# Edge layers as array tiles, and a third lane of source rows picked by matrix products

## The chip, the cores and the metric

The kernel runs on one core of a Trainium2 chip. The metric is the device time of one execution in microseconds (us), the median of the runs shown. TensorE (PE in the profile, PEld its weight loads) multiplies, VectorE is DVE, ScalarE is ACT, GpSimd is POOL, and SyncE is SP. DMAs are issued from the queues of SP, ACT and POOL.

## The reference

A graph of 12500 nodes with 32 features and 400000 edges, sorted by destination, goes through four layers, each followed by a residual sum and a layer norm: attention over the edges, three rounds of mean propagation, a judging layer, and three rounds of normalized propagation. The change lies in the judging layer:

```python
e_feat = jnp.concatenate([x[rol], x[col], edge_attr], axis=-1)   # rol: source, col: destination
h = jax.nn.relu(e_feat @ W1 + b1)      # W1: 96 x 64
v = h @ W2 + b2                        # W2: 64 x 32
x_cand = jax.ops.segment_max(v, col, num_segments=num_nodes)
return jnp.maximum(x_cand, x)
```

## The kernel before

Stages run one after the other, each a block with a program per engine: constants and slots, attention with counting (`attend_and_count`), propagation, judging (`judge_edges`, then `finish_judging`), propagation again. In attention and in judging POOL gathers the rows of the edges' sources from a table in DRAM, one indirect DMA for 128 rows: 3136 of them in attention (L208), 2752 in judging (L1693).

`judge_edges` splits the edges into four quarters, one for each 32 partitions. A step takes 512 edges of each quarter (`CHUNK`), so 2048 edges as 128 partitions x 16 lanes; there are 196 steps, two turns of four written out, then a loop of four steps a pass, then a last turn. The steps use rings of four buffers for rows, and two for what is turned and multiplied. Every engine has its own order, and semaphores tie them:

- SP loads destination rows, attribute rows, the row of keys for three steps ahead (`load_row`), and for each even step the flags `keep` and `neg` of two steps (`load_flags`). The flags' buffers are free again when `held` and `topped` have counted the steps that used them.
- POOL (`gather`) brings 14 lanes of source rows a step (all 16 in the first turn), once `src_turned` has counted the step that last used the ring's slot.
- TensorE does `lift` of step j, `pick` of step j + 2, `send` of step j - 1. `lift` multiplies attributes, destinations and sources (L1777) with block-diagonal weights of 128 x 128, in two halves of the hidden features, so that four quarters of 32 features are done by one product. `send` is the second layer (L1786), again block-diagonal. `pick` makes the other two lanes of source rows: the low ten bits of a source (partition and one of eight columns) become one-hots, `low_hot`, that multiply the node table split into three bfloat16 parts, 24 products a lane (L1800).
- VectorE does `front` of step j (turn the attributes, L1832, and destinations, L1834; scan the destinations along, L1837, which needs the flags; turn the sources, L1843), `select` of step j + 1 (L1849, L1855: of 13 candidates, the one that the high bits name), `top` of step j - 2 (scan of the maxima, L1867; turn back, L1872) and `make_hot` of step j + 3 (eight compares, L1859).
- ScalarE rectifies the hidden features (L1922), lists the next sources and stores the maxima.

Matrices and rows are float32, the picks bfloat16.

Of the kernel before, what the change touches and what calls it, by code (L numbers as in the profile page):

```python
# [18 lines left out]
P = 128  # L19
N_NODES, N_EDGES, FEAT, HID = 12500, 400000, 32, 64  # L20
# [1530 lines left out]
def judge_edges(nc, sb, sem, pb, D, S):  # L1551

    ROWS, HALVES, PARTS = 16, 2, 3
    RING = 4
    PICKED_LANES, LOW, SPLITS = 2, 8, 3
# [4 lines left out]
    KEY_STEPS = 9  # L1560
# [22 lines left out]
    KEY_COLS = PICKS // 4  # L1583
# [4 lines left out]
    low_rows = sb("low_rows", [KEY_COLS, 4 * P], f16)  # L1588
# [3 lines left out]
    x_by_key = x_split[:].rearrange("p (h k) c f -> p h k c f", k=LOW)  # L1592
# [23 lines left out]
    WEIGHTS = 16 * GROUPS * (PARTS + 2)  # L1616
# [66 lines left out]
    with nc.Block() as block:  # L1683
# [21 lines left out]
        def _(sp):  # L1705
            sp.wait_ge(begun, 1)
            for q in range(GROUPS):
                rows = slice(q * FEAT, (q + 1) * FEAT)
                for part in range(PARTS):
                    sp.dma_start(w1[rows, part, :, rows],  # L1710
                                 D.W1[part * FEAT:(part + 1) * FEAT, :].rearrange("f (h j) -> f h j", h=HALVES)).then_inc(w_loaded, 16)
                sp.dma_start(w2[rows, :, rows], D.W2[:, :].rearrange("(h j) f -> j h f", h=HALVES)).then_inc(w_loaded, 16)
                sp.dma_start(b1[rows, :], D.b1[:].rearrange("(h j) -> j h", h=HALVES),
                             allow_slow_non_contiguous=True).then_inc(w_loaded, 16)
# [53 lines left out]
        def _(pe):  # L1768
            def lift(it, u):
# [5 lines left out]
                for half in range(HALVES):  # L1775
                    for part, feat in ((2, attr_feat), (1, dst_feat), (0, src_feat)):
                        last = nc.tensor.matmul(p_hid[:, u % 2, half], w1[:, part, half], feat[:, u % 2],  # L1777
                                                start=(part == 2), stop=(part == 0))
                last.then_inc(lifted, 1)

            def send(it, u):
# [3 lines left out]
                for half in range(HALVES):  # L1785
                    last = nc.tensor.matmul(p_msg[:], w2[:, half], hidden[:, u % 2, half],  # L1786
# [381 lines left out]
```

## Time and profile before

| | us |
|---|---|
| median of 3 runs | 11616.55 |
| lowest, highest | 11612.95, 11633.19 |
| profiled execution: span from first to last instruction | 16186.7 |
| busy in it: PE, PEld | 10104.5, 7448.8 |
| busy in it: DVE, ACT, POOL | 8145.2, 4961.3, 7022.6 |
| its stretches of attention, judging | 340 to 6600, 8640 to 14240 |

The profiled execution is one execution, recorded instruction by instruction. For it the span alone is recorded, with no time around it. Its span is 4570.2 us longer than the median of the runs without a profile, so its waits have to be read with care. Busy times are sums over instructions; TensorE's are pipelined, so its busy time is not a measure of its work.

### The profile page before, as it was taken

What the parts mean: (1) busy time and instruction counts of PE and PEld (TensorE: products, weight loads), DVE (VectorE), ACT (ScalarE), POOL (GpSimd) and SP (SyncE); (2) the same over time, 40 slices, a digit from 0 to 9 for tenths busy, and PEclk for the clock granted to TensorE, in tenths of its full rate; (3) what the DMA queues carried; (4) which work ended last, traced back from release to release, by engine and by line L of the source; (5) the groups of instructions that cost most, each with busy time, mean ns of one, the idle gap of its engine ahead of it and who ended that gap; (6) DMA issues with size and microseconds to landing.
All of it is one profiled execution on the core that took longest, in us unless ns stands there. A gap on an engine that the chain in (4) does not pass through costs nothing. (4 is left out here: it accounts for less than half of the span.)

```text
span 16186.7 us, 282603 instructions
## 1 busy us (share of the span) xinstructions
PE 10104.5 (62%) x108602; PEld 7448.8 (46%) x108602; DVE 8145.2 (50%) x11319; ACT 4961.3 (31%) x9502; POOL 7022.6 (43%) x6941
## 2 busy tenths in 40 slices
PE   2444444444444444399995676666676676659999
PEld 2333333333333333399993333333333333349999
DVE  4454454545444544577783333333333333368778
ACT  1333333333333333366661000000000000026666
POOL 5444444444444444322265444444444444433223
PEclk8555555555555555599997777777777777779999
DMA  4222222222222222399993111111111111149998
GB/s 85 69 69 67 69 69 68 72 66 70 68 69 69 71 67 69 111 355 348 345 348 79 47 47 47 47 47 47 47 47 47 47 47 47 47 162 352 343 343 328
DMA packets 959125, 1957.99 MB, mean 121 GB/s; under 512 B 315235, under 2 KB 556857, under 8 KB 958641
## 3 DMA queue, kind: packets, MB, share of 16 engines
q1 hardware_dynamic: 592057, 1673.80, 28.2%
q0 software_dynamic: 223488, 179.16, 6.1%
q10 hardware_dynamic: 143480, 103.76, 2.3%
q8 instruction: 56, 0.92, 0.0%
q14 instruction: 44, 0.36, 0.0%
HBM read 1577.86 MB, written 381.48 MB: 121 GB/s over the span
## 5 line engine op out<-in xcount | busy, mean ns | idle before, releaser
L208 POOL DMA_INDIRECT edge_rows<-table,edge_list x3136 | 2965.8, 946 | 3308.9 <-ACT edge_list L874 2334.9
L1693 POOL DMA_INDIRECT judge_edges_src_rows<-table,judge_ring x2752 | 2605.0, 947 | 2968.4 <-DVE judge_edges_src_feat L1843 2158.3
L759 PE MATMUL attend_and_count_counts<-attend_and_count_hot_hi,attend_and_count_hot_lo 128*128 128x98 bf16 x15680 | 1588.8, 278 | 1709.3 <-ACT attend_and_count_stage L886 1028.7
L786 DVE TENSOR_TENSOR attend_and_count_hot_hi<-attend_and_count_p_ramp,attend_and_count_key_hi 128x3136 bf16<-128x3136 bf16 x490 | 872.4, 1780 | 2700.7 <-ACT attend_and_count_key_lo L855 1962.5
L759 PEld LDWEIGHTS attend_and_count_counts<-attend_and_count_hot_hi,attend_and_count_hot_lo 128*128 128x128 bf16 x15680 | 1201.9, 132 | 2097.8 <-ACT attend_and_count_stage L886 1207.6
L1542 POOL DMA_INDIRECT x_sb<-slot_sums,last_slot x588 | 918.0, 1561 | 2510.7 <-DMA slot_sums<-propagate_norm_whole 1239.0
L886 ACT CAST attend_and_count_stage<-attend_and_count_counts 128x392 uint8<-128x392 f32 x3920 | 1603.1, 521 | 884.5 <-remote 660.0
L1922 ACT ACTIVATE judge_edges_hidden<-judge_edges_p_hid,judge_edges_b 128x512 f32<-128x512 f32 x392 | 247.8, 683 | 5150.2 <-PE judge_edges_p_hid L1777 3851.2
L1800 PE MATMUL judge_edges_p_pick<-judge_edges_x_split,judge_edges_low_hot 128*128 128x384 bf16 (+1 forms) x9216 | 1621.1, 334 | 209.9 <-issue 166.9
L1849 DVE SCALAR_TENSOR_TENSOR judge_edges_chosen<-ramp_lo,judge_edges_src_high,judge_edges_p_pick 128x416 f32<-128x416 bf16 x384 | 224.5, 625 | 2986.5 <-remote 2981.1
L1800 PEld LDWEIGHTS judge_edges_p_pick<-judge_edges_x_split,judge_edges_low_hot 128*128 128x128 bf16 x9216 | 906.5, 99 | 974.8 <-issue 321.9
L1278 PE MATMUL propagate_mean_p_dense<-split,propagate_mean_part 128*128 128x96 bf16 x24304 | 1110.5, 207 | 238.5 <-ACT propagate_mean_part L1170 186.2
L1278 PE MATMUL propagate_norm_p_dense<-split,propagate_norm_part 128*128 128x96 bf16 x24304 | 1106.4, 207 | 217.9 <-ACT propagate_norm_part L1170 186.3
L747 PE MATMUL attend_and_count_p_back<-ident,attend_and_count_num 128*128 128x128 f32 x392 | 137.6, 454 | 1766.4 <-issue 1185.0
L1278 PEld LDWEIGHTS propagate_mean_p_dense<-split,propagate_mean_part 128*128 128x128 f16 x24304 | 1078.1, 99 | 260.5 <-ACT propagate_mean_part L1170 187.0
L1278 PEld LDWEIGHTS propagate_norm_p_dense<-split,propagate_norm_part 128*128 128x128 f16 x24304 | 1076.5, 99 | 239.2 <-ACT propagate_norm_part L1170 189.0
L1777 PE MATMUL judge_edges_p_hid<-judge_edges_attr_feat,judge_edges_w 128*128 128x512 f32 x784 | 675.7, 920 | 756.1 <-DVE judge_edges_src_feat L1843 425.8
L786 DVE TENSOR_TENSOR attend_and_count_hot_lo<-attend_and_count_p_ramp,attend_and_count_key_lo 128x4096 bf16<-128x4096 bf16 x490 | 1117.7, 2281 | 0.0
L1170 ACT CAST propagate_norm_part<-propagate_norm_raw 128x1536 uint16<-128x1536 uint8 x744 | 1057.9, 1471 | 102.0 <-ACT propagate_norm_whole L1204 46.6
L1170 ACT CAST propagate_mean_part<-propagate_mean_raw 128x1536 uint16<-128x1536 uint8 x744 | 1058.1, 1471 | 95.7 <-ACT propagate_mean_whole L1204 46.7
L747 PEld LDWEIGHTS attend_and_count_p_back<-ident,attend_and_count_num 128*128 128x128 f32 x392 | 62.1, 207 | 1783.4 <-issue 1196.7
L900 ACT COPY attend_and_count_out<-attend_and_count_p_back 128x256 f32<-128x256 f32 x196 | 73.4, 375 | 2502.7 <-remote 2236.7
(301 smaller groups left out, 16525.1 us busy)
## 6 DMA issues: line engine op xcount, KB each, us to landing
propagate_mean_raw<-matrix SPq DMA_DIRECT2D x372, 1568.0 KB
propagate_norm_raw<-matrix SPq DMA_DIRECT2D x372, 1568.0 KB
matrix<-attend_and_count_stage SPq DMA_DIRECT2D x245, 784.0 KB
scan<-attend_and_count_out SPq DMA_DIRECT2D x196, 272.0 KB
edge_rows<-table,edge_list POOLq DMA_INDIRECT x3136
inject<-attend_and_count_zeros SPq DMA_DIRECT2D x49, 1024.0 KB
judge_edges_dst_rows<-inject SPq DMA_DIRECT2D x195, 256.0 KB
judge_edges_attr_rows<-in_edge_attr_dram SPq DMA_DIRECT2D x195, 256.0 KB
```

The source lines that it names most:

```text
L208: nc.gpsimd.indirect_dma_start(out=S.edge_rows[:, u, g, j, :], out_offset=None, in_=D.table0[:, :], in_offset=rows_of(S.edge_list[:, u, g, ...
L759: last = nc.tensor.matmul(counts[:, bank, NH * k:NH * k + NH], hot_lo[:, u, slot, :], hot_hi[:, u, slot, :], start=True, stop=True)
L786: nc.vector.tensor_tensor(hots[:, u].rearrange("p v (h t) -> p v h t", t=2), ramp.rearrange("p (h t) -> p h t", t=2).unsqueeze(1).to_broad ...
L886: nc.scalar.copy(stage[:, w, :, at:at + SLOTS_B], counts[:, r % BANKS, 0:SLOTS_B * NH].rearrange("p (v h) -> p h v", h=NH)).then_inc(stage ...
L1170: last = nc.scalar.copy(counts_as_bits(u % 2, side)[:, s], raw[:, u, s, side.start * PAIR:side.stop * PAIR].rearrange("p (h w t) -> p h t ...
L1278: last = nc.tensor.matmul(p_dense[:, u, 0:3 * FEAT], part[:, u % 2, h].rearrange("p t w -> p (t w)").bitcast(f16), x[:, h].rearrange("p c ...
L1542: nc.gpsimd.indirect_dma_start(out=S.x[:, h, :], out_offset=None, in_=D.slot_sums[0:j * BLOCK, :], in_offset=rows_of(S.last_slot[:, h:h + ...
L1693: nc.gpsimd.indirect_dma_start(out=src_rows[:, u, lane, :], out_offset=None, in_=D.table2[:, :], in_offset=rows_of(ring[:, u, lane:lane + ...
L1777: last = nc.tensor.matmul(p_hid[:, u % 2, half], w1[:, part, half], feat[:, u % 2], start=(part == 2), stop=(part == 0))
L1800: last = nc.tensor.matmul(p_pick[:, lane, 0:many * FEAT], low_hot[:, u % 2, k, lane * P:lane * P + P], x_by_key[:, 0:many, k, c, :], start ...
L1849: last = nc.vector.scalar_tensor_tensor(chosen[:, lane], S.ramp_lo[:, 0:HIGH].unsqueeze(1).to_broadcast([P, FEAT, HIGH]), src_high[:, stre ...
L1922: last = nc.scalar.activation(hidden[:, u % 2, half], p_hid[:, u % 2, half], ACT.Relu, bias=b1[:, half:half + 1])
```

## The change

`lift` no longer uses block-diagonal weights. The weights of each part, 32 x 64, stand once on each quarter's partitions, and each quarter is a product of its own, 32 partitions deep, with its own PSUM bank; even steps write partitions 0 to 63, odd ones 64 to 127. `send` is four products, 64 deep and 32 wide, one per quarter, into the quarter's 32 partitions of one bank. ScalarE rectifies all four quarters in one instruction. TensorE picks three lanes of a step and POOL gathers 13; the wait ahead of `send` moves to before the last lane's picks. The turned destinations lie in SBUF, no longer in PSUM; the table's three parts lie in a tile of the propagation (`S.split`); the eight compares of a step are one.

```diff
-    PICKED_LANES, LOW, SPLITS = 2, 8, 3
+    PICKED_LANES, LOW, SPLITS = 3, 8, 3
-    KEY_STEPS = 9
+    KEY_STEPS, KEY_PARTS = 10, 6
...
-    hidden = sb("hidden2", [P, 2, HALVES, CHUNK], f32)
+    hidden = sb("hidden2", [P, GROUPS, CHUNK], f32)
-    w1 = sb("w1_2", [P, PARTS, HALVES, P], f32)
-    w2 = sb("w2_2", [P, HALVES, P], f32)
-    b1 = sb("b1_2", [P, HALVES], f32)
-    p_hid = pb("p_hid", [P, 2, HALVES, CHUNK], f32)
+    w1 = sb("w1_2", [P, PARTS, HID], f32)
+    w2 = sb("w2_2", [P, FEAT], f32)
+    b1 = sb("b1_2", [P, 1], f32)
+    p_hid = pb("p_hid", [P, GROUPS, CHUNK], f32)
-    firsts = pb("p_firsts", [P, CHUNK], f32)
+    firsts = sb("firsts2", [P, CHUNK], f32)
+    low_id = sb("low_id", [P, LOW, 2], f16)
-    x_split = sb("x_split", [P, HIGH * LOW, SPLITS, FEAT], bf16)
+    def rows_of_quarter(q):
+        return slice(q * FEAT, (q + 1) * FEAT)
+    def rows_of_step(u):
+        return slice(u % 2 * HID, (u % 2 + 1) * HID)
...
-                for half in range(HALVES):
-                    for part, feat in ((2, attr_feat), (1, dst_feat), (0, src_feat)):
-                        last = nc.tensor.matmul(p_hid[:, u % 2, half], w1[:, part, half], feat[:, u % 2],
+                for part, feat in ((2, attr_feat), (1, dst_feat), (0, src_feat)):
+                    for q in range(GROUPS):
+                        last = nc.tensor.matmul(p_hid[rows_of_step(u), q], w1[rows_of_quarter(q), part], feat[rows_of_quarter(q), u % 2],
                                                 start=(part == 2), stop=(part == 0))
...
-            def send(it, u):
+            def await_send(it, u):
                 here = it * RING + u
                 pe.wait_ge(rectified, here + 1)
                 await_count(pe, topped, here)
-                for half in range(HALVES):
-                    last = nc.tensor.matmul(p_msg[:], w2[:, half], hidden[:, u % 2, half],
-                                            start=(half == 0), stop=(half == HALVES - 1))
+            def send(it, u):
+                for q in range(GROUPS):
+                    last = nc.tensor.matmul(p_msg[rows_of_quarter(q), :], w2[rows_of_step(u), :], hidden[rows_of_step(u), q],
+                                            start=True, stop=True)
...
                 for lane in range(PICKED_LANES):
+                    if lane == PICKED_LANES - 1:
+                        between()
...
-            nc.vector.memset(w1[:], 0.0)
-            nc.vector.memset(w2[:], 0.0)
...
-                for k in range(LOW):
-                    last = nc.vector.tensor_scalar(low_hot[:, u % 2, k, :], low_row[:, u], S.node_id[:, k:k + 1], None, ALU.is_equal)
-                last.then_inc(hotted, 1)
+                many = PICKED_LANES * P // 2
+                nc.vector.tensor_tensor(low_hot[:, u % 2].rearrange("p k (e t) -> p k e t", t=2),
+                                        low_row[:, u].rearrange("p (e t) -> p e t", t=2).unsqueeze(1).to_broadcast([P, LOW, many, 2]),
+                                        low_id[:].unsqueeze(2).to_broadcast([P, LOW, many, 2]), ALU.is_equal).then_inc(hotted, 1)
...
-                for half in range(HALVES):
-                    last = nc.scalar.activation(hidden[:, u % 2, half], p_hid[:, u % 2, half], ACT.Relu, bias=b1[:, half:half + 1])
-                last.then_inc(rectified, 1)
+                rows = rows_of_step(u)
+                nc.scalar.activation(hidden[rows], p_hid[rows], ACT.Relu, bias=b1[rows, :]).then_inc(rectified, 1)
```

## Rows read from the trace of the kernel before

**Rows 1.** Busy time by stage: PE, PEld, DVE, ACT, POOL, clock, DMA share, GB/s.

```profile
340.00:6600.00 6260.00, 2747.17 (x21024) 2344.07 (x21024) 3117.25 (x2561) 2371.09 (x6481) 2951.72 (x3125) 0.55 0.23 69
6800.00:8570.00 1770.00, 1680.37 (x37198) 1650.28 (x37198) 1382.62 (x2434) 1113.60 (x1137) 603.01 (x378) 0.99 0.93 346
8640.00:14240.00 5600.00, 3863.74 (x12345) 1695.69 (x12344) 1874.21 (x3280) 274.46 (x581) 2574.28 (x2725) 0.75 0.17 46
```

**Rows 2.** Gather groups: count, busy us, mean ns, idle before and its releasers.

```profile
L208 POOL DMA_INDIRECT edge_rows<-table,edge_list x3136 | 2965.8, 946 | 3308.9 <-ACT edge_list L874 2334.9 <-issue 948.9 <-DMA table<-re_slots_and_nodes_table 25.1
L1693 POOL DMA_INDIRECT judge_edges_src_rows<-table,judge_ring x2752 | 2605.0, 947 | 2968.4 <-DVE judge_edges_src_feat L1843 2158.3 <-issue 809.8 <-ACT judge_ring L1915 0.3
```

**Rows 3.** Busy time in three stretches of one pair of judging steps.

```profile
11015.00:11033.00 18.00, 11.95 (x57) 6.21 (x56) 10.34 (x19) 1.47 (x3) 0.00 (x0) 0.97 0.18 63
11033.00:11047.00 14.00, 14.00 (x58) 6.96 (x58) 9.03 (x16) 1.36 (x3) 10.48 (x12) 0.90 0.30 90
11047.00:11070.00 23.00, 9.15 (x12) 2.59 (x11) 0.00 (x0) 0.00 (x0) 15.95 (x17) 0.63 0.08 13
```

**Rows 4.** TensorE in order of time, a stretch with gaps: start, us, instruction.

```profile
11114.92 1.01 PE L1777 MATMUL judge_edges_p_hid<-judge_edges_dst_feat,judge_edges_w 128*128 128x512 f32 x1 [1.51 <-issue]
11117.01 1.01 PE L1777 MATMUL judge_edges_p_hid<-judge_edges_dst_feat,judge_edges_w 128*128 128x512 f32 x1 [1.08 <-issue]
```

**Rows 5.** TensorE in order of time, a stretch without gaps.

```profile
11076.68 8.13 PE L1800 MATMUL judge_edges_p_pick<-judge_edges_x_split,judge_edges_low_hot 128*128 128x416 bf16 x48
11084.65 1.88 PE L1786 MATMUL judge_edges_p_msg<-judge_edges_hidden,judge_edges_w 128*128 128x512 f32 x4
11090.17 1.89 PE L1777 MATMUL judge_edges_p_hid<-judge_edges_attr_feat,judge_edges_w 128*128 128x512 f32 x2 [3.65 <-DVE judge_edges_src_feat L1843]
...
11094.52 1.02 PE L1777 MATMUL judge_edges_p_hid<-judge_edges_attr_feat,judge_edges_w 128*128 128x512 f32 x2
...
11096.24 1.02 PE L1777 MATMUL judge_edges_p_hid<-judge_edges_src_feat,judge_edges_w 128*128 128x512 f32 x2
11097.10 8.25 PE L1800 MATMUL judge_edges_p_pick<-judge_edges_x_split,judge_edges_low_hot 128*128 128x416 bf16 x48
```

**Rows 6.** VectorE in order of time, around the wait for flags.

```profile
11017.82 1.27 DVE L1867 TENSOR_TENSOR_SCAN judge_edges_best<-judge_edges_neg,judge_edges_best,judge_edges_p_msg 128x512 f32<-128x512 bf16 x1
...
11020.16 1.61 DVE L1859 TENSOR_SCALAR judge_edges_low_hot<-judge_edges_low_row,node_id 128x256 bf16<-128x256 f16 x8
...
11030.20 1.28 DVE L1837 TENSOR_TENSOR_SCAN judge_edges_dst_feat<-judge_edges_keep,judge_edges_dst_feat,judge_edges_p_firsts 128x512 f32<-128x512 bf16 x1 [6.87 <-DMA judge_edges_neg<-neg_flags]
11031.39 1.01 DVE L1843 STREAM_TRANSPOSE judge_edges_src_feat<-judge_edges_src_rows 128x512 f32<-128x512 f32 x1
11032.26 1.13 DVE L1849 SCALAR_TENSOR_TENSOR judge_edges_chosen<-ramp_lo,judge_edges_src_high,judge_edges_p_pick 128x416 f32<-128x416 bf16 x2
11033.43 1.02 DVE L1855 TENSOR_REDUCE judge_edges_src_rows<-judge_edges_chosen 128x64 f32<-128x832 f32 x1
```

**Rows 7.** The SP queue at the same place.

```profile
11020.02 0.56 SPq L1751 DMA_DIRECT2D judge_edges_neg<-neg_flags  x1
```

**Rows 8.** Groups of the judging stage and their nearest rows, shapes kept apart.

```profile
L786 DVE TENSOR_TENSOR attend_and_count_hot_hi<-attend_and_count_p_ramp,attend_and_count_key_hi 128x3136 bf16<-128x3136 bf16 x490 | 872.4, 1780 | 2700.7 <-ACT attend_and_count_key_lo L855 1962.5
...
L1777 PE MATMUL judge_edges_p_hid<-judge_edges_attr_feat,judge_edges_w 128*128 128x512 f32 x784 | 675.7, 920 | 756.1 <-DVE judge_edges_src_feat L1843 425.8 <-issue 330.0
...
L1859 DVE TENSOR_SCALAR judge_edges_low_hot<-judge_edges_low_row,node_id 128x256 bf16<-128x256 f16 x1536 | 315.7, 287 | 0.0
...
L1922 ACT ACTIVATE judge_edges_hidden<-judge_edges_p_hid,judge_edges_b 128x512 f32<-128x512 f32 x392 | 247.8, 683 | 5150.2 <-PE judge_edges_p_hid L1777 3851.2 <-issue 1279.6 <-remote 19.4
...
L1849 DVE SCALAR_TENSOR_TENSOR judge_edges_chosen<-ramp_lo,judge_edges_src_high,judge_edges_p_pick 128x416 f32<-128x416 bf16 x384 | 224.5, 625 | 2986.5 <-remote 2981.1 <-PE judge_edges_p_pick L1800 5.4
...
L1832 DVE STREAM_TRANSPOSE judge_edges_attr_feat<-judge_edges_attr_rows 128x512 f32<-128x512 f32 x196 | 202.7, 1034 | 0.7 <-DMA judge_edges_low_row<-pick_rows 0.6
...
L1834 DVE STREAM_TRANSPOSE judge_edges_p_firsts<-judge_edges_dst_rows 128x512 f32<-128x512 f32 x196 | 144.9, 739 | 0.0
```

**Rows 9.** VectorE at the start of judging.

```profile
8596.72 0.70 DVE L1822 MEMSET judge_edges_w<- 128x768 f32 x1 [14.65 <-PEq L1183]
```

More of the change, by code:

```diff
@@ L1551, in judge_edges @@
 def judge_edges(nc, sb, sem, pb, D, S):
-    ROWS, HALVES, PARTS = 16, 2, 3
+    ROWS, PARTS = 16, 3
     RING = 4
-    PICKED_LANES, LOW, SPLITS = 2, 8, 3
+    PICKED_LANES, LOW, SPLITS = 3, 8, 3
     HIGH = -(-NH // LOW)
@@ L1615, in judge_edges @@
     hotted, picked, selected = (sem(f"judge_pick_{what}") for what in ("one_hots_made", "rows_multiplied", "rows_selected"))
-    WEIGHTS = 16 * GROUPS * (PARTS + 2)
+    WEIGHTS = 16 * (GROUPS * PARTS + 2 * 2)
+    def rows_of_quarter(q):
+        return slice(q * FEAT, (q + 1) * FEAT)
+    def rows_of_step(u):
+        return slice(u % 2 * HID, (u % 2 + 1) * HID)
     def of_quarters(tile):
@@ L1707, in _ @@
             for q in range(GROUPS):
-                rows = slice(q * FEAT, (q + 1) * FEAT)
                 for part in range(PARTS):
[L1710 to L1714, printed above, removed]
+                    sp.dma_start(w1[rows_of_quarter(q), part, :], D.W1[part * FEAT:(part + 1) * FEAT, :]).then_inc(w_loaded, 16)
+            for u in range(2):
+                sp.dma_start(w2[rows_of_step(u), :], D.W2[:, :]).then_inc(w_loaded, 16)
+                sp.dma_start(b1[rows_of_step(u), :], D.b1[:].unsqueeze(1), allow_slow_non_contiguous=True).then_inc(w_loaded, 16)
             def load(it, u):
@@ L1800, in pick @@
                             last = nc.tensor.matmul(p_pick[:, lane, 0:many * FEAT], low_hot[:, u % 2, k, lane * P:lane * P + P],
-                                                    x_by_key[:, 0:many, k, c, :], start=(n + c == 0), stop=(n == LOW - 1 and c == SPLITS - 1))
+                                                    S.split[:, k::LOW, c, :], start=(n + c == 0), stop=(n == LOW - 1 and c == SPLITS - 1))
                 last.then_inc(picked, 1)
             def one(it, u):
+                sends = not (isinstance(it, int) and it + u == 0)
+                ready = (lambda: await_send(*before(it, u, 1))) if sends else (lambda: None)
                 lift(it, u)
                 if is_picked(*ahead(it, u, 2)):
-                    pick(*ahead(it, u, 2))
-                if not (isinstance(it, int) and it + u == 0):
+                    pick(*ahead(it, u, 2), between=ready)
+                else:
+                    ready()
+                if sends:
                     send(*before(it, u, 1))
             pe.wait_ge(keyed, 2)
-            for part in range(4):
-                last = nc.tensor.transpose(p_pick[0:KEY_COLS, 0, part * P:part * P + P],
+            for part in range(KEY_PARTS):
+                last = nc.tensor.transpose(p_pick[0:KEY_COLS, part // 3, part % 3 * P:part % 3 * P + P],
                                            src_low[:, part * KEY_COLS:part * KEY_COLS + KEY_COLS], S.ident[:])
@@ L1817, in _ @@
             over_steps(pe, one)
+            await_send(TURNS - 1, RING - 1)
             send(TURNS - 1, RING - 1)
@@ L1895, in _ @@
             link(nc.vector.tensor_copy(src_high[:], src_high_i[:].rearrange("p k l -> p (k l)")))
-            x_part = [x_split[:, 0:NH, c, :] for c in range(SPLITS)]
+            link(nc.vector.tensor_copy(low_id[:], S.node_id[:, 0:LOW].unsqueeze(2).to_broadcast([P, LOW, 2])))
+            x_part = [S.split[:, :, c, :] for c in range(SPLITS)]
             link(nc.vector.tensor_copy(x_part[0], S.x[:]))
@@ L1952, in _ @@
             act.wait_ge(keys_turned, 1)
-            nc.scalar.copy(low_rows[:], p_pick[0:KEY_COLS, 0, :]).then_inc(keys_kept, 1)
+            nc.scalar.copy(low_rows[:].rearrange("c (b a) -> c b a", b=2), p_pick[0:KEY_COLS, 0:2, 0:3 * P]).then_inc(keys_kept, 1)
             act.wait_ge(keys_kept, 1)
@@ L2062, in graph_layers @@
     D.slot_sums = dram("slot_sums", [SLOTS, FEAT], f32)
-    D.pick_rows = dram("pick_rows", [E_PAD // 8], f16)
+    D.pick_rows = dram("pick_rows", [E_PAD // 16 * 3], f16)
     with ExitStack() as whole:
```

7 lines of the change are left out of this document (3 added, 4 removed).

## The prediction

> **What bounds the kernel now.** I read the time by stages first, then who waits in the two stages that take most of it, then two consecutive steps of the judging stage instruction by instruction. The profiled span is 16186.7 us and the median of the runs is 11616.55 us, so the first question is which waits exist only under the profile. [rows 1] shows attention (6260 us) and judging (5600 us) at granted clocks of 0.55 and 0.75, while propagation runs 37198 matmuls in 1770 us at 0.99. [rows 2] shows that POOL, which issues the row gathers of attention and judging, sat idle for 2334.9 us waiting for ScalarE's list of attention and for 2158.3 us waiting for VectorE's turned source rows in judging. Take both out: 16186.7 - 2334.9 - 2158.3 = 11693.5 us, 0.7% above the median. That is the reading I build on: in the timed runs POOL hardly waits in either stage, and the gathers set their length. In the profile POOL waits because TensorE falls behind: in one pair of steps TensorE got 57 and 58 matmul records into 18 and 14 us, and then 12 into 23 us [rows 3]; in that last stretch matmuls of 1.01 us start 2.1 us apart with nothing to wait for but "issue" [rows 4]. Propagation has ten times as many records per microsecond without such gaps, so I take the gaps for a cost of being profiled beside gathers, and count them in no term below.
>
> A gather costs (2605.0 + 809.8) / 2752 = 1.241 us, busy plus the pause behind it [rows 2]. A step has 14 of them: 17.37 us, for 192 of the 196 steps. Beside that, a step before costs TensorE 12 records of the first layer at 0.43 us (the six from 11094.52 to 11097.10 take 2.58 us) = 5.2, 48 picks in 7.97 (11076.68 to 11084.65), and 1.88 for the second layer: 15.0 us [rows 5]. VectorE has some 10.6 us of work [rows 6, 8]. So POOL is the longest by 2.3 us a step.
>
> There is one more chain, over two steps, and it matters for the change. The flags of a pair of steps are loaded into buffers that the scan of the maxima (L1867) has just left. The scan ends at 11019.09, the second flag load is issued at 11020.02 [rows 7], and the scan over destinations that needs it starts at 11030.20 [rows 6]: 11.1 us. Then scan and turned sources, 2.2 us to 11032.40; first layer, 6.9 us with its slow start after the idle time (11090.17 to 11097.10) [rows 5]; picks 8.2; selection 2.1; scan of the maxima 1.3. Sum 31.8 us for two steps, against POOL's 34.7. It is hidden by 2.9 us a pair.
>
> **The change, part by part.**
>
> *The third lane.* 192 gathers leave POOL: 192 x 1.241 = -238 us; 13 a step are 16.13 us, 32.3 a pair. TensorE gets 24 more picks a step: 72 x 7.97 / 48 = 11.96, with the end of the last some 12.2 us [rows 5], so +4.0. The selection on VectorE grows from two products (0.625 us each [rows 8]) and a sum of 1.02 us [rows 6] to three products and a sum half as long again: 3.3 us with the hand-over, +1.1. The key row that SP loads grows from 64 to 96 KB a step; it is wanted three steps later, a ring of four covers it, cost nothing; without cover it would queue the next step's rows, and 48 us of lead would have to be used up first.
>
> *The layers as array tiles.* Twelve full-array records of the first layer become 24: each float32 product is two records (784 for 392 calls of one operand [rows 8]), now for four quarters and three parts, no longer for two halves. The second layer goes from 4 records to 8. No row shows two tiles in the array at once, so I bound this from both sides. If the four tiles share the time, there are 6 and 2 slots of 0.43 us: 2.6 and 0.9, with ends 2.8 and 1.1 (now 5.2 and 1.9). If nothing overlaps, 24 and 8 slots: 10.3 and 3.4. I take the sharing end for the likeliest case: the four tiles read different partitions, lie on different rows (or columns) of the array and write different banks (or partitions), so their data give none a reason to wait; only the order of issue could, which is the second rival. The Trainium skill, "TensorE: Matmul & The Clock Gate", Part 3 (measured speedup), gives 3.07 for four row tiles of 512 columns; by that the first layer would be an estimated 24 x 0.43 / 3.07 = 3.4 us rather than 2.6.
>
> *One rectification.* ScalarE's two passes of 0.683 us over 512 columns become one over 2048 columns on 64 partitions: at the rate of the old pass, 2.7 us [rows 8]. It runs under the 12.2 us of picks; if that cover went, the second layer would start 1.4 us later. The wait for it moves ahead of the last lane: 24 picks queue behind it. By then 8 us of picks have passed and rectification and scan were started a step earlier: nothing.
>
> *One compare.* Eight compares (1.61 us together [rows 6]; 8 x 0.287 by [rows 8]) become one over 3072 elements; the nearest row is attention's compare of 3136, 1.78 us, so 1.75. Destinations now turn into SBUF, as the attributes do: 1.03 for 0.74 us, under the flags' 11.1 us. VectorE sums to about 12 us of 16: hidden.
>
> *The opening.* A 0.70 us memset [rows 9] and a smaller one go, 16 weight loads stand for 20, two transposes and a copy are added, each once: within 5 us either way, taken as 0.
>
> *The sum.* The chain over two steps becomes 11.1 + 2.2 + 3.3 (selection, longer than the first layer's 2.8, and picks wait for it) + 12.2 + 3.3 + 1.3 = 33.4 us. TensorE has 2 x 16.1 = 32.2, POOL 32.3. So the flag chain passes POOL and becomes the bound: 16.7 us a step for 17.37. Gain 0.67 x 192 = 129 us: in the profile's terms 11694 - 129 = 11565 with POOL's waits out, against the median 11617 - 129 = **11490 us**. If the flags land faster, the floor is the gathers: 11617 - 238 = 11379.
>
> **The rivals.**
>
> *Tiles in pairs: slower.* The two records of one product use the same rows of the array, so the second can't start before the first has streamed. If matmuls start only in program order, tile 2's first record waits for tile 1's second, and only neighbours overlap: 12 + 1 slots for the first layer, 4 + 1 for the second: 5.6 + 12.2 + 2.2 = 20.0 us a step, longer than POOL and the flag chain both. That is 2.6 x 192 = +500 us: 12,115 us. It decides from the point where the two layers take more than 17.37 - 12.2 = 5.2 us together. For it: the two records of one operand stand behind each other in every row of the first layer [rows 5]. Against it: no row shows that another tile's record couldn't pass. The same page of the Trainium skill, Part 3 (what overlaps and what doesn't), states the rule: matmuls start and end strictly in program order, only weight loads are pulled ahead. By that rule this rival comes true; the trace agrees in so far as its records of one operand are strictly one behind the other, but has no tiles.
>
> *Nothing overlaps.* 10.3 + 12.2 + 3.4 = 25.9 us a step, +8.5 x 192 = +1640: 13,250 us. Against it: it would need four tiles on different rows to lock each other out.
>
> *No change.* The gathers go, but the flag chain takes all of it back. From 33.4 to 34.7 us it needs 1.3 us a pair: a first layer at half clock does it (a slot is 0.85 us after the idle 3.65 us, [rows 5]), or flags landing in 12.4 us. 11,595 to 11,640 us. For it: the flags were waited for in the profile [rows 6]. Against it: TensorE idles only some 1.2 us a pair, less than now.
>
> *The gathers were not the bound.* Then 11693.5 would meet the median by chance, and the time could move by nothing but TensorE's longer step. I count it under "no change".
>
> **How the numbers follow.** Sharing tiles, 11,365 to 11,595: 0.54. No change, 0.10. Pairs, 11,990 to 12,200 (layers of 7.1 to 8.2 us): 0.30. No overlap: 0.06. The predicted time is that of the first; its own range is 11,365 to 11,595. The range to hold 8 in 10 must reach into the pairs: 11,365 to 12,130. A change below 0.2% (23 us) can't be told from none here. Faster 0.54, the same 0.09, slower 0.37.
>
> **What the profile after would show.** Right: 2560 gathers at 1.24 us; in a stretch without gaps, the 24 first-layer records of a step within 3 us, four starting close together; 72 picks in 12 us; flag waits still ended by the flag load. Wrong: first-layer records of neighbouring quarters a full 0.43 us apart (pairs), 5.6 us a step, and POOL waiting for turned sources even where TensorE has no gaps. The profiled span itself may rise, since TensorE issues 104 records a step for 64; it is not my forecast. I am wrong above all if issue order holds the tiles apart.

## The result, and the profile after

The changed kernel takes 11655.51 us (median of 6 runs, 11637.21 to 11670.51) against 11623.55 for the kernel before (6 runs): a ratio of 1.0027, 95% interval 1.0016 to 1.0037. It is slower by 32 us, where 11490 was forecast. Its profiled execution took 11637.21 us with a span of 11635.2, so this trace is not stretched. The trace of before was; I therefore profiled the kernel before once more (below, "before again": span 11646.3, time 11647.99), and compare with that trace.

The gathers of judging, in the columns of [rows 2], first after:

```profile
L1700 POOL DMA_INDIRECT judge_edges_src_rows<-table,judge_ring x2560 | 2690.1, 1051 | 780.1 <-issue 778.9 <-ACT judge_ring L1929 1.2
```

and before again:

```profile
L1693 POOL DMA_INDIRECT judge_edges_src_rows<-table,judge_ring x2752 | 2616.4, 951 | 839.0 <-issue 821.0 <-ACT judge_ring L1915 14.9 <-DVE judge_edges_src_feat L1843 3.1
```

POOL waits for nobody in either kernel: its idle time is the pause of 0.3 us behind each gather, to whomever the view puts it down. So the gathers set the length of judging in both. But 192 gathers fewer take more time: 2690.1 + 780.1 = 3470.2 us against 2616.4 + 839.0 = 3455.4. (The stage is 14.8 us longer between these two executions, and their spans even differ by 11 us the other way; the 32 us are the difference of the medians. The profiled execution of after is the fastest of its six, and that of before again lies 24 us above the median of before.) A gather costs 1.356 us after, 1.256 before: 13 a step are 17.62 us, 14 were 17.58. The fastest kernel below, in which nothing lengthens a gather, brings the same 2560 in 2420.9 + 780.2 = 3201.1 us. So 269.1 us have been added to the gathers of the changed kernel.

Where they sit is seen in the order of time, VectorE beside POOL (after; start, duration, instruction):

```profile
8000.72 0.94 POOL L1700 DMA_INDIRECT judge_edges_src_rows<-table,judge_ring  x1 [0.30 <-issue]
8001.09 1.71 DVE L1871 TENSOR_TENSOR judge_edges_low_hot<-judge_edges_low_row,judge_edges_low_id 128x3072 bf16<-128x3072 f16 x1
8001.97 1.65 POOL L1700 DMA_INDIRECT judge_edges_src_rows<-table,judge_ring  x1 [0.31 <-issue]
8002.72 1.03 DVE L1844 STREAM_TRANSPOSE judge_edges_attr_feat<-judge_edges_attr_rows 128x512 f32<-128x512 f32 x1
8003.61 1.00 DVE L1846 STREAM_TRANSPOSE judge_edges_firsts<-judge_edges_dst_rows 128x512 f32<-128x512 f32 x1
8003.92 0.95 POOL L1700 DMA_INDIRECT judge_edges_src_rows<-table,judge_ring  x1 [0.30 <-issue]
8004.64 1.28 DVE L1849 TENSOR_TENSOR_SCAN judge_edges_dst_feat<-judge_edges_keep,judge_edges_dst_feat,judge_edges_firsts 128x512 f32<-128x512 bf16 x1
8005.17 1.51 POOL L1700 DMA_INDIRECT judge_edges_src_rows<-table,judge_ring  x1 [0.30 <-issue]
8006.98 0.94 POOL L1700 DMA_INDIRECT judge_edges_src_rows<-table,judge_ring  x1 [0.30 <-issue]
...
8016.72 1.73 DVE L1871 TENSOR_TENSOR judge_edges_low_hot<-judge_edges_low_row,judge_edges_low_id 128x3072 bf16<-128x3072 f16 x1
8016.97 2.30 POOL L1700 DMA_INDIRECT judge_edges_src_rows<-table,judge_ring  x1 [0.30 <-issue]
```

and the same two places before again:

```profile
8006.08 1.28 DVE L1837 TENSOR_TENSOR_SCAN judge_edges_dst_feat<-judge_edges_keep,judge_edges_dst_feat,judge_edges_p_firsts 128x512 f32<-128x512 bf16 x1 [6.20 <-DMA judge_edges_neg<-neg_flags]
8006.56 0.94 POOL L1693 DMA_INDIRECT judge_edges_src_rows<-table,judge_ring  x1 [0.30 <-issue]
...
8014.83 1.62 DVE L1859 TENSOR_SCALAR judge_edges_low_hot<-judge_edges_low_row,node_id 128x256 bf16<-128x256 f16 x8
8015.31 0.97 POOL L1693 DMA_INDIRECT judge_edges_src_rows<-table,judge_ring  x1 [0.30 <-issue]
```

A gather takes 0.94 us, but the one that starts under the one compare takes 1.65 or 2.30, and the one under the scan over destinations 1.51. Both long ones under a compare end 0.82 us after the compare's own end (8003.62 against 8002.80, 8019.27 against 8018.45). That holds for the whole stage: 192 gathers, one per compare, end 0.82 us after it (0.81 to 0.82 for the middle 80%) and exceed 0.944 us by 196.8 us in all; 165 under the scan end 0.75 us after it and exceed by 72.6 us. Together that is 269.4 us, all of the 269.1. A gather that began before the compare, as at 8000.72, is not lengthened, nor is one under a transpose. Before again, no gather under the scan is lengthened; 117 that start under the eight compares are, but by 8.7 us in all.

The rest of the change, TensorE in order of time (after):

```profile
8010.99 1.06 PE L1793 MATMUL judge_edges_p_msg<-judge_edges_hidden,judge_edges_w 64*32 64x512 f32 x8
8011.98 1.09 PE L1782 MATMUL judge_edges_p_hid<-judge_edges_attr_feat,judge_edges_w 32*64 32x512 f32 x8
8012.89 1.04 PE L1782 MATMUL judge_edges_p_hid<-judge_edges_dst_feat,judge_edges_w 32*64 32x512 f32 x8
8013.75 1.04 PE L1782 MATMUL judge_edges_p_hid<-judge_edges_src_feat,judge_edges_w 32*64 32x512 f32 x8
8014.72 12.11 PE L1809 MATMUL judge_edges_p_pick<-split,judge_edges_low_hot 128*128 128x416 bf16 x72
```

Against [rows 5], the first layer took 8014.72 - 8011.98 = 2.74 us for 5.2, the second 0.99 for 1.9. Cut to narrower windows the same view splits the eight records of the first line:

```profile
8011.98 0.66 PE L1782 MATMUL judge_edges_p_hid<-judge_edges_attr_feat,judge_edges_w 32*64 32x512 f32 x4
8012.46 0.61 PE L1782 MATMUL judge_edges_p_hid<-judge_edges_attr_feat,judge_edges_w 32*64 32x512 f32 x4
```

Four records run beside each other in 0.66 us, and the other four follow 0.48 us later: the four tiles share the time.

VectorE's and ScalarE's groups that answer to [rows 8] (after: line, count, busy, mean ns):

```profile
L1871 DVE TENSOR_TENSOR judge_edges_low_hot<-judge_edges_low_row,judge_edges_low_id 128x3072 bf16<-128x3072 f16 x192 | 330.1, 1719 | 0.0
L1936 ACT ACTIVATE judge_edges_hidden<-judge_edges_p_hid,judge_edges_b 64x2048 f32<-64x2048 f32 x196 | 384.7, 1963 | 1131.7 <-PE judge_edges_p_hid L1782 1131.7
L1849 DVE TENSOR_TENSOR_SCAN judge_edges_dst_feat<-judge_edges_keep,judge_edges_dst_feat,judge_edges_firsts 128x512 f32<-128x512 bf16 x196 | 251.8, 1285 | 682.1 <-DMA judge_edges_neg<-neg_flags 678.2
L1846 DVE STREAM_TRANSPOSE judge_edges_firsts<-judge_edges_dst_rows 128x512 f32<-128x512 f32 x196 | 197.1, 1005 | 0.0
```

VectorE's two changed instructions cost it what was forecast: compare 1.72 us (1.75 forecast), destinations 1.00 (1.03). What was not forecast is what they cost POOL.

### The profile page after: what moved, and what is told of

It is laid out like the page before. It is cut to its first block and busy times, and to the rows that moved or that the text cites. A ratio compares the mean times of both kernels' runs of the same rounds, so it can differ in the third digit from the quotient of the medians.

```text
span 11635.2 us, 296734 instructions
## 1 busy us (share of the span) xinstructions
PE 9339.7 (80%) x116348; PEld 7314.3 (63%) x116348; DVE 8396.3 (72%) x10166; ACT 5081.8 (44%) x9306; POOL 7155.9 (62%) x6749
## 5 line engine op out<-in xcount | busy, mean ns | idle before, releaser
L1700 POOL DMA_INDIRECT judge_edges_src_rows<-table,judge_ring x2560 | 2690.1, 1051 | 780.1 <-issue 778.9
L1809 PE MATMUL judge_edges_p_pick<-split,judge_edges_low_hot 128*128 128x384 bf16 (+1 forms) x13824 | 2327.1, 330 | 7.3 <-DVE judge_edges_src_rows L1867 4.4
L1809 PEld LDWEIGHTS judge_edges_p_pick<-split,judge_edges_low_hot 128*128 128x128 bf16 x13824 | 1337.2, 98 | 1095.4 <-issue 124.6
L886 ACT CAST attend_and_count_stage<-attend_and_count_counts 128x392 uint8<-128x392 f32 x3920 | 1567.5, 517 | 158.7 <-PE attend_and_count_counts L759 158.4
L786 DVE TENSOR_TENSOR attend_and_count_hot_hi<-attend_and_count_p_ramp,attend_and_count_key_hi 128x3136 bf16<-128x3136 bf16 x490 | 872.3, 1780 | 855.3 <-ACT attend_and_count_key_lo L855 855.0
L786 DVE TENSOR_TENSOR attend_and_count_hot_lo<-attend_and_count_p_ramp,attend_and_count_key_lo 128x4096 bf16<-128x4096 bf16 x490 | 1117.2, 2280 | 0.0
L1936 ACT ACTIVATE judge_edges_hidden<-judge_edges_p_hid,judge_edges_b 64x2048 f32<-64x2048 f32 x196 | 384.7, 1963 | 1131.7 <-PE judge_edges_p_hid L1782 1131.7
L1929 ACT COPY judge_ring<-spare 128x16 int32 (+1 forms) x192 | 39.1, 204 | 1901.8 <-DMA judge_edges_src_rows<-table,judge_ring 1901.3
L1849 DVE TENSOR_TENSOR_SCAN judge_edges_dst_feat<-judge_edges_keep,judge_edges_dst_feat,judge_edges_firsts 128x512 f32<-128x512 bf16 x196 | 251.8, 1285 | 682.1 <-DMA judge_edges_neg<-neg_flags 678.2
L1180 DVE TENSOR_SCALAR propagate_norm_part<-propagate_norm_raw 128x4736 uint16<-128x4736 uint16 x372 | 530.0, 1425 | 62.4 <-issue 28.0
L1180 DVE TENSOR_SCALAR propagate_mean_part<-propagate_mean_raw 128x4736 uint16<-128x4736 uint16 x372 | 524.5, 1410 | 57.9 <-issue 24.2
L1278 PE MATMUL propagate_norm_p_dense<-spare,propagate_norm_part 128*128 128x96 bf16 x12152 | 546.8, 207 | 19.0 <-ACT propagate_norm_part L1170 9.5
```

Of the source, the lines that this page charges most:

```text
L786: nc.vector.tensor_tensor(hots[:, u].rearrange("p v (h t) -> p v h t", t=2), ramp.rearrange("p (h t) -> p h t", t=2).unsqueeze(1).to_broad ...
L886: nc.scalar.copy(stage[:, w, :, at:at + SLOTS_B], counts[:, r % BANKS, 0:SLOTS_B * NH].rearrange("p (v h) -> p h v", h=NH)).then_inc(stage ...
L1180: nc.vector.tensor_scalar(bits[:, :, :, 0], pairs_of, 255, None, ALU.bitwise_and)
L1278: last = nc.tensor.matmul(p_dense[:, u, 0:3 * FEAT], part[:, u % 2, h].rearrange("p t w -> p (t w)").bitcast(f16), x[:, h].rearrange("p c ...
L1700: nc.gpsimd.indirect_dma_start(out=src_rows[:, u, lane, :], out_offset=None, in_=D.table2[:, :], in_offset=rows_of(ring[:, u, lane:lane + ...
L1809: last = nc.tensor.matmul(p_pick[:, lane, 0:many * FEAT], low_hot[:, u % 2, k, lane * P:lane * P + P], S.split[:, k::LOW, c, :], start=(n ...
```

## The experiments

My theory, formed on the records above: a VectorE instruction that reads both inputs from SBUF keeps POOL's next gather waiting until it ends. Before, the node numbers were a scalar per partition and the destinations lay in PSUM, so neither instruction was of that kind; the change made both so. Rivals: the tiles or the third lane slow the gathers (more DMA, more PSUM traffic); the flag chain of the forecast is the bound and the longer gathers are hidden under it; or the lanes gain nothing anyway.

**Eight compares again**, the rest of the change kept.

```diff
-                many = PICKED_LANES * P // 2
-                nc.vector.tensor_tensor(low_hot[:, u % 2].rearrange("p k (e t) -> p k e t", t=2),
-                                        low_row[:, u].rearrange("p (e t) -> p e t", t=2).unsqueeze(1).to_broadcast([P, LOW, many, 2]),
-                                        low_id[:].unsqueeze(2).to_broadcast([P, LOW, many, 2]), ALU.is_equal).then_inc(hotted, 1)
+                for k in range(LOW):
+                    last = nc.vector.tensor_scalar(low_hot[:, u % 2, k, :], low_row[:, u], S.node_id[:, k:k + 1], None, ALU.is_equal)
+                last.then_inc(hotted, 1)
```

> The changed kernel with the eight single-input compares of before (now over 384 elements) in place of the one compare of two SBUF inputs. In the changed kernel a gather takes 1.355 us for 1.241 before, and the gathers that run longer than 0.944 us lie under the one compare (197 us in all) or under the scan of the destinations (73 us). Theory 'two SBUF inputs hold POOL up': the 197 us go, gathers fall to about 1.28 us, and the time to 11655 - 197 = 11458, or to about 11480 where the flag chain (16.7 us a step) then binds. Rival 'three lanes slow the gathers' (more traffic of key rows and products): gathers stay at 1.35 us, time 11655 within 25. Rival 'VectorE's work': eight compares take longer than one, so the time would rise.

Its gathers, in the columns of [rows 2]:

```profile
L1700 POOL DMA_INDIRECT judge_edges_src_rows<-table,judge_ring x2560 | 2496.5, 975 | 824.0 <-issue 812.4 <-ACT judge_ring L1928 10.4 <-DVE judge_edges_src_feat L1855 1.2
```

11532.57 us, ratio 0.9924 (0.991 to 0.9937). One edit of the compare alone turns the change from a loss to a gain: 123 us. The gathers fall from 2690.1 to 2496.5 us busy; those under the scan still exceed by 60.3 us, those under the eight compares by 15.7. It is 50 to 75 us above what I expected. The gathers no longer bind alone: POOL pauses 48 times for more than 0.5 us, up to 2.8 us, which it never does after. That it is the flag chain which then holds it is likely by the later runs, but no run shows it for this kernel.

**The kernel before with the one compare** (two lanes, full-array layers).

```diff
+    low_id = sb("low_id", [P, LOW, 2], f16)
...
-                for k in range(LOW):
-                    last = nc.vector.tensor_scalar(low_hot[:, u % 2, k, :], low_row[:, u], S.node_id[:, k:k + 1], None, ALU.is_equal)
-                last.then_inc(hotted, 1)
+                many = PICKED_LANES * P // 2
+                nc.vector.tensor_tensor(low_hot[:, u % 2].rearrange("p k (e t) -> p k e t", t=2),
+                                        low_row[:, u].rearrange("p (e t) -> p e t", t=2).unsqueeze(1).to_broadcast([P, LOW, many, 2]),
+                                        low_id[:].unsqueeze(2).to_broadcast([P, LOW, many, 2]), ALU.is_equal).then_inc(hotted, 1)
```

> The kernel before (14 gathers a step, full-array layers) with the one compare of the change, over two lanes. Theory 'two SBUF inputs hold POOL up': the compare of 2048 elements takes some 1.2 us and holds a gather up by about 0.6 of that, as the 1.73 us one does (1.03 us each): 0.7 x 192 = +130 us, 11755. Rival 'three lanes slow the gathers': no change, 11624 within 25. Rival 'cheaper on VectorE': no change or a little faster.

Its gathers in the same columns:

```profile
L1694 POOL DMA_INDIRECT judge_edges_src_rows<-table,judge_ring x2752 | 2685.4, 976 | 838.7 <-issue 811.9 <-ACT judge_ring L1918 24.7 <-DVE judge_edges_src_feat L1844 2.1
```

11697.40 us, 1.0066 (1.0053 to 1.008): +75 us with neither tiles nor a third lane, so neither is needed to hold the gathers. 187 gathers are held, by 83.7 us in all. I expected +130: this compare takes 1.18 us for 1.72, and a gather is held 0.45 us by it, not 0.7, since it waits only for what is left of the compare when it starts.

**The kernel before with destinations in SBUF**, and nothing else.

```diff
-    firsts = pb("p_firsts", [P, CHUNK], f32)
+    firsts = sb("firsts2", [P, CHUNK], f32)
```

> The kernel before with the turned destinations in SBUF, no longer in PSUM, and nothing else. Theory 'two SBUF inputs hold POOL up': the scan over destinations now has both inputs in SBUF; in the changed kernel it held 165 gathers up by 73 us, so +60 to +80 us, about 11695. Rival 'only the compare matters': 11624 within 25.

11691.39 us, 1.0059 (1.0045 to 1.0073): +69 us, as expected. 142 gathers are held under the scan, by 64.7 us in all; their group is at 2675.4 us busy, 972 ns mean.

**The change with both operands in PSUM**: node numbers and destinations there; to make room, the hidden features take two banks on 128 partitions, which also makes the rectification 128x1024 and lets the first layer of a step start only when the step before it has been rectified.

```diff
-    hidden = sb("hidden2", [P, GROUPS, CHUNK], f32)
+    hidden = sb("hidden2", [P, 2, GROUPS // 2, CHUNK], f32)
...
-    p_hid = pb("p_hid", [P, GROUPS, CHUNK], f32)
+    p_hid = pb("p_hid", [P, GROUPS // 2, CHUNK], f32)
-    firsts = sb("firsts2", [P, CHUNK], f32)
+    firsts = pb("p_firsts", [P, CHUNK], f32)
...
+    p_low_id = pb("p_low_id", [P, CHUNK], f32)[:, 0:LOW]
+    low_id = p_low_id.bitcast(f16).rearrange("p (k t) -> p k t", t=2)
...
-                await_count(pe, rectified, here - 1)
+                await_count(pe, rectified, here)
...
```

> The changed kernel with the compare's node numbers and the turned destinations in PSUM, for which the hidden features use two banks on all 128 partitions in place of four banks on 64. One compare, three lanes, array tiles stay. Theory 'two SBUF inputs hold POOL up': gathers fall to 1.24 us, 13 a step are 16.1 us; by the gathers alone 11655 - 274 = 11381, by the flag chain (16.7 us a step) about 11480; so 11380 to 11490, with the flag wait on VectorE's path. Rival 'three lanes slow the gathers': 11655 within 25.

The same places of this kernel in order of time:

```profile
8011.51 1.71 DVE L1873 TENSOR_TENSOR judge_edges_low_hot<-judge_edges_low_row,judge_edges_p_low_id 128x3072 bf16<-128x3072 f16 x1
8011.98 0.94 POOL L1702 DMA_INDIRECT judge_edges_src_rows<-table,judge_ring  x1 [0.30 <-issue]
...
8014.47 0.94 POOL L1702 DMA_INDIRECT judge_edges_src_rows<-table,judge_ring  x1 [0.30 <-issue]
8014.81 1.28 DVE L1851 TENSOR_TENSOR_SCAN judge_edges_dst_feat<-judge_edges_keep,judge_edges_dst_feat,judge_edges_p_firsts 128x512 f32<-128x512 bf16 x1
8015.72 0.94 POOL L1702 DMA_INDIRECT judge_edges_src_rows<-table,judge_ring  x1 [0.30 <-issue]
```

its gathers, in the columns of [rows 2]:

```profile
L1702 POOL DMA_INDIRECT judge_edges_src_rows<-table,judge_ring x2560 | 2420.5, 946 | 861.1 <-issue 860.2 <-ACT judge_ring L1932 0.6 <-DVE judge_edges_src_feat L1857 0.3
```

and one of its waits (who, for what: us in total, times, longest):

```profile
DVE judge_edges_dst_feat L1851 <- DMA judge_edges_neg<-neg_flags: 696.6, 97, 8.6
```

11499.94 us, 0.9893 (0.9878 to 0.9908), 10 us above the expected range. The compare is as long as in the changed kernel (1.71 us) and a gather begins under it in the same way, yet takes 0.94 us; no gather is held by either instruction, and the mean is 946 ns. In the two instructions themselves only the place of one operand differs. POOL now pauses 67 times for more than 0.5 us, up to 3.0 us, so something else binds beside the gathers. The scan's 97 waits for flags do not say what: it has 97 in the changed kernel too (678.2 us), and 96 before again (613.1 us), where they are hidden. The next run shows that it is the chain of flags. From the first gather to the last the stage takes (9522.94 - 6242.57) / 196 = 16.74 us a step, 33.5 a pair; the forecast's chain was 33.4.

**The flags loaded apart**, on that kernel, and alone on the changed one.

```diff
-            def load_flags(it, b):
+            def load_flags(it, b, flags, kept, used, ready):
...
-                await_count(sp, held, freed)
-                await_count(sp, topped, freed)
+                await_count(sp, used, freed)
...
-                    load_flags(it, u // 2)
+                    load_flags(it, u // 2, keep, D.keep, held, flagged)
+                else:
+                    load_flags(it, u // 2, neg, D.neg, topped, neg_loaded)
...
+                dve.wait_ge(neg_loaded[u // 2], it * 16 + 16)
```

> The kernel with compare and scan reading PSUM (11500 us), and in it the flags loaded apart: keep as soon as the scan of the destinations has left its buffer, neg, which only the scan of the maxima needs, one step later. Theory 'the flag chain binds once the gathers run free': the wait of VectorE for flags (697 us) goes, 13 gathers of 1.245 us are 16.2 us a step, time 11420 to 11460. Rival 'TensorE and the selection bind' (15.7 us and hand-overs): the flag wait turns into a wait for picks and the time stays at 11500 within 15.

The gathers of the kernel with both edits, in the same columns:

```profile
L1703 POOL DMA_INDIRECT judge_edges_src_rows<-table,judge_ring x2560 | 2420.9, 946 | 780.2 <-issue 779.2 <-ACT judge_ring L1934 0.6 <-DVE judge_edges_src_feat L1858 0.3
```

11377.16 us, 0.9785 (0.9772 to 0.9798), the fastest of this study. The wait for flags is gone, POOL pauses at most 0.3 us again, a gather costs 1.250 us, and the stage is 16.33 us a step. The time is 43 us below what I expected here. It meets the forecast's floor, the gathers alone at 11379, partly by luck: against the 11626.87 us of before in the same series the gain is 250 us, not 238, and some 9 us of that are what the eight compares of before cost its gathers.

> The changed kernel with the flags loaded apart and nothing else; compare and scan still read two SBUF inputs. Theory 'the held-up gathers bind the changed kernel': 11655 within 25, the flag wait turns into a wait for gathered rows. Rival 'the flag chain ate the gain', as forecast: the chain's 11 us go and the time falls by 100 us or more.

11683.32 us, 1.0051 (1.0035 to 1.0066): without the flags' wait the changed kernel becomes 28 us slower, not faster. The chain of flags was not its bound, although the scan waited 678.2 us for them. The scan, no longer late, now starts beside a gather every time: it holds 196 of them by 111.3 us, for 165 by 72.6 (+38.7), the compare about the same (194.9).

**Full-array layers with three lanes** (and eight compares): what the tiles are worth.

```diff
-                for part, feat in ((2, attr_feat), (1, dst_feat), (0, src_feat)):
-                    for q in range(GROUPS):
-                        last = nc.tensor.matmul(p_hid[rows_of_step(u), q], w1[rows_of_quarter(q), part], feat[rows_of_quarter(q), u % 2],
-                                                start=(part == 2), stop=(part == 0))
+                for half in range(HALVES):
+                    for part, feat in ((2, attr_feat), (1, dst_feat), (0, src_feat)):
+                        last = nc.tensor.matmul(p_hid[:, u % 2, half], w1[:, part, half], feat[:, u % 2],
+                                                start=(part == 2), stop=(part == 0))
...
```

> Three lanes with eight compares (11533 us), but the two layers as the full-array products of before. Theory 'the tiles give TensorE the room for the third lane': TensorE needs 5.2 + 12.2 + 1.9 = 19.3 us a step for some 17.0 now, so +2.5 x 192 = +480, about 12010, and POOL waits for turned sources. Rival 'tiles bring nothing': 11533 within 30.

TensorE of this kernel in order of time, from one step's picks to the next:

```profile
8010.09 12.10 PE L1811 MATMUL judge_edges_p_pick<-split,judge_edges_low_hot 128*128 128x416 bf16 x72
8022.03 1.88 PE L1795 MATMUL judge_edges_p_msg<-judge_edges_hidden,judge_edges_w 128*128 128x512 f32 x4
8023.75 1.02 PE L1784 MATMUL judge_edges_p_hid<-judge_edges_attr_feat,judge_edges_w 128*128 128x512 f32 x2
...
8028.90 11.41 PE L1811 MATMUL judge_edges_p_pick<-split,judge_edges_low_hot 128*128 128x416 bf16 x68
```

11856.58 us, 1.0196 (1.018 to 1.0211), so 324 us above its partner with tiles (11532.57). TensorE is the bound: from picks to picks it takes 18.81 us a step without a gap, in the mean of all steps too. The partner takes 17.09 in that mean, the fastest kernel 16.24. I expected 153 us more. Some 94 of them come from taking the three terms with the ends of their last records, 19.3 us, where the lines show 11.94 + 1.72 + 5.15 = 18.81 from start to start. With these layers the third lane is a loss (1.0196), with the tiles a gain (0.9924).

**Both operands in PSUM with two lanes.**

```diff
-    PICKED_LANES, LOW, SPLITS = 3, 8, 3
+    PICKED_LANES, LOW, SPLITS = 2, 8, 3
...
```

> The kernel with compare and scan reading PSUM, tiles kept, but two lanes: 14 gathers a step. Theory 'the gathers bind': 14 x 1.245 = 17.4 us a step, the time of before, 11624 within 25, although TensorE has about 4 us a step less work than with three lanes. Rival 'tiles or the one compare bring a gain of their own': below 11590.

11613.22 us, 0.9988 (0.9979 to 0.9998), 10 runs: the time of the kernel before within 14 us. Its 2752 gathers take 946 ns and POOL never pauses for more than 0.3 us. Tiles without fewer gathers gain next to nothing, and some 9 of the 14 us are what the eight compares cost the gathers of before: the third lane is the gain.

**The kernel before again**, profiled only.

> The kernel before, unchanged, profiled once more. The forecast took POOL's waits of 2335 and 2158 us and the gaps of TensorE in its profile (span 16187 us for a median of 11624) for a cost of the profile. If so, a profile without that cost shows a span near 11620, gathers of judging at 1.241 us with hardly a wait, and 17.4 us a step; if the waits are the kernel's own, the span is near 16190 again and the waits stay.

Its gather row stands above. Of the 2158.3 us that POOL waited for turned source rows in the first profile [rows 2], 3.1 are left, and none of its pauses is longer than 0.3 us; of the 2334.9 us in attention 23.9 are left. Those waits belonged to that one profiled execution and not to the kernel, as the prediction assumed. But this execution too was recorded beside gathers and has none of them, so recording alone does not make them; what did is not shown. TensorE in judging beside the other kernels, the stretch 6400 to 9400 us in the columns of [rows 1], before again:

```profile
6400.00:9400.00 3000.00, 2720.42 (x10949) 1374.84 (x10948) 1665.46 (x2911) 251.35 (x513) 2270.41 (x2394) 0.94 0.31 76
```

after:

```profile
6400.00:9400.00 3000.00, 2774.80 (x17702) 1381.48 (x17701) 1887.82 (x1870) 368.36 (x340) 2325.66 (x2213) 0.97 0.28 77
```

and the best kernel:

```profile
6400.00:9400.00 3000.00, 2928.05 (x19229) 1477.85 (x19228) 2002.08 (x2035) 243.53 (x369) 2267.69 (x2404) 1.00 0.32 84
```

The granted clock is 0.94, 0.97 and 1.00 of the 2.4 GHz level: higher after than before, so it does not explain the loss.

**The held time as a sum.** Added to the floor that the best kernel shows, or to before, the excess read from each trace gives the measured time to 10 us, but for the last row:

| kernel | base | held under compare + scan | sum | measured |
|---|---|---|---|---|
| after | 11377 | 196.8 + 72.6 | 11646 | 11655.5 |
| flags apart alone | 11377 | 194.9 + 111.3 | 11683 | 11683.3 |
| before, one compare | 11622 | 83.7 | 11706 | 11697.4 |
| before, destinations in SBUF | 11622 | 64.7 | 11687 | 11691.4 |
| eight compares | 11377 | 15.7 + 60.3 | 11453 | 11532.6 |

The third row counts 8.7 us too many: its base still holds the gathers that eight compares lengthen; without them the sum is 11697. The last one misses by 80 us. It takes 16.94 us a step, and in it selection waits 419.5 us for picks, as in the kernel with both operands in PSUM (447.7), while only 156.6 after. That speaks for the flag chain, which bound that kernel at 11500 and which this sum does not hold; no run of eight compares with the flags loaded apart shows it.

## Why the prediction was wrong

**The step that failed is "One compare"**: "VectorE sums to about 12 us of 16: hidden", with the destinations in SBUF "under the flags' 11.1 us". What the two edits cost POOL was put at nothing. The durations were right and VectorE had the time. But an instruction can cost the engine next to it without being late itself, and that engine, POOL, was the one that I had found to be the bound. Each compare costs a gather 1.03 us and most scans 0.44: 269 us, against the 236 us that the lane brings where nothing is held. The price could have been bounded: I priced the compare by attention's, which runs beside gathers too, and did not look at where its operands lie. That compare (L786 in [rows 8]) has one input in PSUM, `p_ramp`, and in the trace after it lengthens no gather. The row gave the right duration for another kind of instruction.

The trace of before even had the right kind. In attention, L815 adds two tensors that both lie in SBUF, `peak` and `neg`, and a gather starts under it:

```profile
1055.95 0.68 DVE L815 TENSOR_TENSOR attend_and_count_args<-attend_and_count_peak,attend_and_count_neg 128x512 f32<-128x512 f32 x1
1056.06 1.39 POOL L208 DMA_INDIRECT edge_rows<-table,edge_list  x1 [0.30 <-issue]
```

The gather takes 1.39 us and ends 0.82 us after L815. So do 18 of the 19 gathers that start under it in that trace (the other starts in its last 0.05 us), while L816, whose first input `p_score` lies in PSUM, lengthens none of its 12. By that row the one compare had a price, and at 1.75 us it is longer than the 1.25 us from gather to gather, so it catches one in every step.

The Trainium skill, "SBUF — State Buffer", section "Who interferes with whom", says that VectorE's second SBUF input comes through a read interface that it shares with GpSimd, that the shared pair is locked exclusively, and that an instruction with at most one SBUF input does not contend, outside of two-port modes, which `tensor_scalar` can enter. The traces agree: gathers wait to the end of the compare (0.82 us from there to their own), and with one operand in PSUM none does. The eight compares, which are `tensor_scalar` with one SBUF input, do hold gathers (8.7 us before, 15.7 us in the changed kernel), which fits that exception; no run here tests it. The section also infers that a `tensor_tensor` leaves GpSimd's descriptor generation alone. Here the gathers are just that, and they were held 1.03 us under each; the measurement decides.

Point by point:

- *POOL's waits are the profile's, the gathers bind.* Shown in the second profile of before: its span is 11646.3 us, and POOL hardly waits. The price of 1.241 us is 1.250 where nothing holds a gather: the forecast spread the pauses over 2752 gathers, but 94 of them had theirs inside a longer wait. [rows 4], read as part of the last stretch of [rows 3], lie 45 us behind it; nothing hangs on that.
- *The third lane, -238 us.* Shown, once the held time is gone: 11613.22 to 11377.16 is -236 us, both kernels bound by their gathers with nothing held (the second also has its flags loaded apart, without which its gathers would not bind). Three lanes of picks take 12.1 us, as forecast.
- *Tiles share the array.* Shown: 2.74 and 0.99 us, forecast 2.6 to 2.8 and 0.9 to 1.1. The rival "tiles in pairs" (5.6 us, 12,115) and "nothing overlaps" are refuted by four records in 0.66 us. The estimate of 3.4 us by the measured speedup of the Trainium skill ("TensorE: Matmul & The Clock Gate", Part 3) was longer than the 2.74 us; the measurement decides. By the rule of strict program order in the Trainium skill ("TensorE: Matmul & The Clock Gate", Part 3) the pairs would have come if the two records of a product are issued one behind the other; the records do not show the order of issue, only that the seconds start behind the firsts of the other tiles.
- *One rectification.* 1.96 us, forecast 2.7, hidden.
- *The flag chain, 33.4 us a pair.* It did not bind in the changed kernel, because the gathers were longer still (17.62 us a step for 16.7). In the kernel in which no gather is held it did, at 33.5 us, and the time was 11500 where 11490 was forecast. So this term was right for a kernel in which the failed step costs nothing.
- *Direction.* Faster was given 0.54 and slower 0.37, the latter for tiles that do not overlap. The loss came from a mechanism that was no rival.

## What to carry to other kernels

When one engine is the bound, price every edit on its neighbours by what it does to that engine, not only by its own duration: here, whether a VectorE instruction beside gathers reads one or two inputs from SBUF. Look for a neighbour of that kind in the trace at hand, even in another stage. Fewer, larger instructions are no gain by themselves: eight compares of one SBUF input kept VectorE busy 2.0 us a step for 1.7, and the kernel gained 123 us by them; the fastest kernel here has the large instruction with its small constant operand in PSUM (eight compares with the destinations in PSUM were not run). And a chain that is hidden today, here by a forecast 2.9 us a pair, is the next bound when the first goes: with the held time and the flag chain both removed, the change gives 2.15%.

## What the runs showed of the hardware

- A row gather of POOL that starts under a VectorE instruction with both inputs in SBUF, early enough to be caught by its end, ends 0.82 us (compare, and L815 of attention) or 0.75 us (scan) after that instruction; one that started before it takes its usual 0.944 us. So the loss of a gather depends on the phase: 0.71 and 1.36 us in the two shown, and the same scan held 165 or 196 gathers when it came at another time.
- With one of the two operands in PSUM the same compare and the same scan hold no gather; eight short compares with one SBUF input hold 117 of them by 8.7 us in all.
- The float32 products of 32x64 tiles run four abreast: 24 records of 512 columns in 2.74 us, where 12 full-array records took 5.15 (kernel with full-array layers and three lanes).
- A profiled execution can be far longer than the kernel's usual time: 16186.7 us of span once and 11646.3 another time, for the same kernel and with two waits of over 2000 us that the second trace does not have. What stretched the first is not shown.
